# One correlation product per block: Q-K products summed on GpSimd behind a half-swap by DMA, and the Q and K transforms moved within the period

**Trace summary.** One profiled execution on the slowest core, in us unless ns is written; L12 is line 12 of the kernel. 1 busy time (PEld: TensorE's weight loads), 2 busy tenths in 40 slices (PEclk: granted clock), 3 DMA queues, 4 the chain that ended last, 5 costly groups with the idle time before them and its releaser, 6 DMA issues.

```text
span 1399.8 us, 22993 instructions
## 1 busy us (share of the span) xinstructions
PE 1287.2 (92%) x7344; PEld 1069.7 (76%) x7344; DVE 997.9 (71%) x2211; ACT 723.5 (52%) x1401; POOL 592.1 (42%) x567
## 2 busy tenths in 40 slices
PE   3589999999999998568999999999999999999976
PEld 2467777787777786457888888888888888888864
DVE  3788888888888884278577667756775686668541
ACT  5755555555555531166555555555554564556421
POOL 2554554555545442143344334434443444335300
PEclk8899999999999998799999999999999999999996
DMA  6323333322222211322011001110111011101000
GB/s 237 100 68 91 92 106 111 98 83 83 83 83 83 85 51 45 122 92 90 17 60 58 33 30 60 45 45 30 60 45 45 30 60 45 45 30 62 0 16 30
DMA packets 42682, 92.63 MB, mean 66 GB/s; under 512 B 4753, under 2 KB 22289, under 8 KB 42641
## 3 DMA queue, kind: packets, MB, share of 16 engines
q1 hardware_dynamic: 42640, 92.11, 20.5%
HBM read 62.67 MB, written 16.78 MB: 57 GB/s over the span
## 4 chain that ended last, share of the span: by engine, by line
PE 33%; DVE 12%; issue 8%; ACT 3%; POOL 2%; DVEq 0%; DMA 0%; POOLq 0%; ACTq 0%
PE ps_f L83 5%; PE ps_f L85 5%; PE ps_f L84 5%; PE ps_t L1502 5%; DVE neg_row_max L1338 4%; PE ps_o L83 3%; PE ps_o L85 3%; PE ps_o L84 3%; PE ps_s L83 2%; DVE probs_t_lo L1352 2%; PE ps_s L84 2%; PE ps_s L85 2%; DVE bn L1304 1%; DVE x L1360 1%; ACT probs L1207 1%
## 5 line engine op out<-in xcount | busy, mean ns | idle before, releaser
L1130 POOL TENSOR_SCALAR probs<-probs,row_inv,tanh_gates 128x1024 f32<-128x1024 f32 x128 | 154.2, 1205 | 244.6 <-DVE row_inv L1345 239.4
L1338 DVE TENSOR_REDUCE neg_row_max<-ps_s 128x1 f32<-128x1024 f32 x128 | 155.3, 1213 | 73.2 <-PE ps_s L85 71.9
L1207 ACT ACTIVATE probs<-ps_s,neg_row_max 128x1024 f32<-128x1024 f32 x128 | 143.4, 1121 | 64.5 <-DVE neg_row_max L1338 64.4
L1352 DVE TENSOR_TENSOR probs_t_lo<-ps_t,probs_t_hi 128x512 fp32r<-128x512 f32 x256 | 164.0, 682 | 16.0 <-ACT probs_t_hi L1216 16.0
L1216 ACT ACTIVATE probs_t_hi<-ps_t 128x512 fp32r<-128x512 f32 x256 | 138.5, 594 | 45.6 <-PE ps_t L1502 45.6
L83 PE MATMUL ps_o<-probs_t_hi,v_t_lo 128*128 128x256 f32 x512 | 152.5, 298 | 5.0 <-DVE x L1360 4.4
L1502 PE MATMUL ps_t<-ident,probs 128*128 128x128 f32 x1024 | 139.3, 276 | 16.6 <-DVE probs_t_lo L1352 8.7
L1502 PEld LDWEIGHTS ps_t<-ident,probs 128*128 128x128 f32 x1024 | 116.0, 140 | 49.8 <-POOL probs L1130 18.1
L85 PE MATMUL ps_o<-probs_t_hi,v_t_hi 128*128 128x256 f32 x512 | 145.5, 284 | 0.0
L84 PE MATMUL ps_o<-probs_t_lo,v_t_hi 128*128 128x256 f32 x512 | 145.5, 284 | 0.0
L83 PE MATMUL ps_s<-q_hi,c_lo 128*128 128x512 f32 x256 | 106.1, 414 | 16.5 <-POOL q_lo L1114 15.8
(11 more groups left out here) (208 smaller groups left out, 3318.7 us busy)
## 6 DMA issues: line engine op xcount, KB each, us to landing
x_ln<-in_x SPq DMA_DIRECT2D x16, 512.0 KB, 3.3
ctx<-in_ctx SPq DMA_DIRECT2D x16, 512.0 KB, 4.2
x_res<-in_x SPq DMA_DIRECT2D x16, 512.0 KB, 4.1
x_dram<-x SPq DMA_DIRECT2D x16, 512.0 KB, 2.9
x2in<-x_dram SPq DMA_DIRECT2D x16, 512.0 KB, 3.2
ctx_stage<-in_ctx SPq DMA_DIRECT2D x16, 512.0 KB, 4.2
ctx_stage<-in_ctx_t SPq DMA_DIRECT2D x16, 512.0 KB, 3.7
out<-z SPq DMA_DIRECT2D x16, 512.0 KB, 2.7
```

The lines of the kernel that those rows point to most:

```text
L1130: nc.gpsimd.tensor_scalar(pr[n % 2][:, :], pr[n % 2][:, :], rinv[:, n:n + 1], tg[:, 0:1], ALU.mult, ALU.mult).then_inc(prob_r, 1)
L1207: nc.scalar.activation(pr[n % 2][:, :], ps_s[n % 2][:, :], ACT.Exp, bias=nmx[:, n:n + 1], accum_out=rsum[:, n:n + 1]).then_inc(exp_r, 1)
L1338: nc.vector.tensor_reduce(nmx[:, n:n + 1], ps_s[n % 2][:, :], AX.X, ALU.max, negate=True).then_inc(max_r, 1)
L1352: nc.vector.tensor_tensor(ptl[g % 2][part], ps_t[h][:, :].rearrange("p (k t) -> p k t", t=P), pth[g % 2][part].bitcast(FP), ALU.subtract). ...
```

**Starting point.**

- median of three runs: 1396.51 us (1396.18 to 1398.8)
- profiled execution: 1401.53 us, span 1399.8 us
- TensorE busy: 1287.2 us (92%)
- VectorE busy: 997.9 us (71%)
- ScalarE busy: 723.5 us (52%)
- GpSimd busy: 592.1 us (42%)

**Reference program.**

```python
# per head and channel, over the 128 positions of a block
qf = jnp.fft.fft(q, axis=2)          # q = layernorm(x)
kf = jnp.fft.fft(k, axis=2)          # k = v = ctx
corr = jnp.fft.ifft(qf * jnp.conj(kf), axis=2).real
w, idx = jax.lax.top_k(corr.transpose(0, 1, 3, 2), 9)
w = jax.nn.softmax(w, axis=-1)
for i in range(9):
    g = jnp.minimum(idx[:, :, None, :, i] + pos, L - 1)
    out = out + w[:, :, None, :, i] * jnp.take_along_axis(v, g, axis=2)
x = x + tanh(g_xattn[0]) * out
x = x + tanh(g_ffn[0]) * routed_lora_ffn(layernorm(x))   # 1024x1024, 8 experts of rank 16
x = x + tanh(g_xattn[1]) * attention(ctx, layernorm(x), ctx)
x = x + tanh(g_ffn[1]) * clamped_lora_ffn(layernorm(x))
```

**Change tried.** VectorE makes one product of Q's transform with the negated imaginary parts and one with the real parts, each over the full block. The first product's halves are exchanged by two DMAs into `ew`, GpSimd adds them to the second, and one product per group follows. The four part products of a half become two of double size, over stacked tiles. On every engine the order within the period changes: Q's transform of block b+2 and the copies of the transposed y of block b come at the end of the period, K's transforms come ahead of the inverses, `x2_step` comes a period later, and the loads of the context and of x come a period earlier in the queue. The diff is cut; renamed tiles, semaphores and setup are left out.

```diff
-    ca = 2.0 / L * np.concatenate([np.cos(cyc), np.cos(cyc)])
-    ca[0] = 1.0 / L
-    ca[L // 2] = alt / L
-    cb = 2.0 / L * np.concatenate([-np.sin(cyc), np.sin(cyc)])
-    cb[0] = cb[L // 2] = 0.0
+    co = 2.0 / L * np.concatenate([np.cos(cyc), np.sin(cyc)])
+    co[0] = 1.0 / L
+    co[L // 2] = alt / L
...
-        vr = [sb(f"v_re_{s}", [P, D]) for s in range(2)]
-        vi = [sb(f"v_im_{s}", [P, D]) for s in range(2)]
-        vn = [sb(f"v_re_nyq_{s}", [P, D]) for s in range(2)]
-        kc, ks = sb("k_cyc", [P, D]), sb("k_cyc_swapped", [P, D])
-        c1, c2 = sb("corr_a_less_8", [P, D]), sb("corr_b_less_9", [P, D])
...
+        vr, vi, vn = ([v[s][:, n, :] for s in range(2)] for n in range(3))
+        z1, z2 = sb("z_re_k_re", [P, 2, D]), sb("k_im_z_im", [P, 2, D])
+        zr, kr2, ki2, zi = z1[:, 0, :], z1[:, 1, :], z2[:, 0, :], z2[:, 1, :]
+        c1, c2 = sb("corr_less_8", [P, D]), sb("prod_im_less_9", [P, D])
...
-                sp.dma_start(kc[0:P // 2, :], vr[s][0:P // 2, :]).then_inc(vr_copied, 16)
-                sp.dma_start(ks[P // 2:P, :], vr[s][0:P // 2, :]).then_inc(vr_copied, 16)
+                sp.dma_start(kr2[0:P // 2, :], vr[s][0:P // 2, :]).then_inc(vr_copied, 16)
 
             def spread_vi(b, s):
                 sp.wait_ge(vi_sb, b + 1)
-                sp.dma_start(kc[P // 2:P, :], ks[0:P // 2, :]).then_inc(vi_copied, 16)
-                sp.dma_start(vn[s][0:1, :], ks[0:1, :]).then_inc(vi_copied, 16)
+                sp.dma_start(ki2[P // 2:P, :], vi[s][0:P // 2, :]).then_inc(vi_copied, 16)
+                sp.wait_ge(vn_sb, b + 1)
+                sp.dma_start(kr2[P // 2:P, :], vn[s][0:P // 2, :]).then_inc(vr_copied, 16)
+
+            def swap_u(b):
+                sp.wait_ge(prod_u, b + 1)
+                sp.nop(nofuse=True)
+                if over(b, 1):
+                    sp.wait_ge(diff_r, 2 * b)
+                sp.dma_start(ew[0:P // 2, :], c2[P // 2:P, :]).then_inc(u_swapped, 16)
+                sp.dma_start(ew[P // 2:P, :], c2[0:P // 2, :]).then_inc(u_swapped, 16)
...
+                if has(b + 1):
+                    swap_u(b + 1)
...
+                if has(b + 3):
+                    load_c(b + 3)
+                    load_xq(b + 3)
...
+            def spectrum(b, h):
+                pool.wait_ge(u_swapped, 32 * (b + 1))
+                pool.wait_ge(prod_t, b + 1)
+                nc.gpsimd.tensor_tensor(c1[:, cols(h)], c1[:, cols(h)], ew[:, cols(h)], ALU.add).then_inc(spec_r, 1)
...
             def period(b, s):
+                if has(b + 1):
+                    spectrum(b + 1, 0)
+                    spectrum(b + 1, 1)
...
+                    act.wait_ge(setup_dve, 6)
+                nc.scalar.activation(vi[s], ps_b[:, :], ACT.Copy, scale=not_first[:, 0:1]).then_inc(vi_sb, 1)
+                nc.scalar.activation(vn[s][0:1, :], ps_b[0:1, :], ACT.Copy).then_inc(vn_sb, 1)
+                nc.scalar.activation(ki2[0:P // 2, :], ps_b[0:P // 2, :], ACT.Copy,
+                                     scale=minus_not_first[0:P // 2, 0:1]).then_inc(ki2_sb, 1)
...
-                if has(b + 2):
-                    x_ln(b + 2)
-                if has(b - 1):
-                    router_exp(b - 1)
-                if has(b + 2):
-                    q_high(b + 2)
                 if has(b + 1):
                     corr_exp(b + 1, 0)
                     corr_exp(b + 1, 1)
                 if has(b - 1):
-                    ht_out(b - 1)
+                    router_exp(b - 1)
+                if has(b + 2):
+                    x_ln(b + 2)
+                    q_high(b + 2)
                 if has(b + 2):
                     vr_out(b + 2, s)
                 if at(b, -1):
                     split_weights((SPLITS_AT[0], SPLITS_AT[1]))
                 if has(b + 2):
                     vi_out(b + 2, s)
+                if has(b - 1):
+                    ht_out(b - 1)
                 if at(b, -2):
                     split_weights((0, SPLITS_AT[0]))
                 if has(b):
                     x1_ln(b)
+                    yt_out(b, 0)
+                    yt_out(b, 1)
                 if has(b + 1):
                     scale_w(b + 1, 0)
                     scale_w(b + 1, 1)
...
-            def products(b):
+            def product_im(b):
                 dve.wait_ge(q_mm, b + 1)
+                dve.wait_ge(vi_copied, 16 * (b + 1))
+                dve.wait_ge(ki2_sb, b + 1)
+                if over(b, 1):
+                    dve.wait_ge(diff_r, 2 * b)
+                nc.vector.tensor_tensor(c2[:, :], ps_a[:, :], ki2, ALU.mult).then_inc(prod_u, 1)
+
+            def product_re(b):
                 dve.wait_ge(vr_copied, 32 * (b + 1))
-                dve.wait_ge(vi_copied, 32 * (b + 1))
                 if over(b, 1):
                     dve.wait_ge(wt_mm, 2 * b)
-                for h in range(2):
-                    nc.vector.tensor_tensor(c1[:, cols(h)], ps_a[:, cols(h)], kc[:, cols(h)],
-                                            ALU.mult).then_inc(prod_ab, 1)
-                    nc.vector.tensor_tensor(c2[:, cols(h)], ps_a[:, cols(h)], ks[:, cols(h)],
-                                            ALU.mult).then_inc(prod_ab, 1)
+                nc.vector.tensor_tensor(c1[:, :], ps_a[:, :], kr2, ALU.mult).then_inc(prod_t, 1)
...
-                re, im = ps_b[:, cols(0)], ps_b[:, cols(1)]
-                nc.vector.tensor_tensor(zr[:, cols(h)], re, vr[s][:, cols(h)], ALU.mult)
-                nc.vector.tensor_tensor(kc[:, cols(h)], im, vi[s][:, cols(h)], ALU.mult).then_inc(part_r, 1)
-                nc.vector.tensor_tensor(zi[:, cols(h)], im, vn[s][:, cols(h)], ALU.mult)
-                nc.vector.tensor_tensor(ks[:, cols(h)], re, vi[s][:, cols(h)], ALU.mult).then_inc(part_r, 1)
+                both = ps_b[:, :].rearrange("p (n c) -> p n c", n=2)
+                nc.vector.tensor_tensor(z1[:, :, cols(h)], both, v[s][:, 0:2, cols(h)], ALU.mult).then_inc(part_r, 1)
+                nc.vector.tensor_tensor(z2[:, :, cols(h)], both, v[s][:, 1:3, cols(h)], ALU.mult).then_inc(part_r, 1)
...
+                if has(b + 1):
+                    product_im(b + 1)
+                if has(b - 2):
+                    x2_step(b - 2)
+                if has(b + 1):
+                    product_re(b + 1)
+                if at(b, -1):
+                    split_weights((0, SPLITS_AT[0]))
                 if has(b):
                     wt_low(b, 0)
                     wt_low(b, 1)
-                if has(b + 1):
-                    products(b + 1)
                 if has(b):
                     parts(b, s, 0)
                 if has(b - 1):
@@ -742,6 +766,11 @@
                 if has(b + 1):
                     neg_max(b + 1, 0)
                     neg_max(b + 1, 1)
+                if has(b):
+                    parts(b, s, 1)
+                if has(b + 1):
+                    top_8(b + 1, 0)
+                    top_8(b + 1, 1)
                 if has(b - 1):
                     inverse_exp_sum(b - 1)
                     keep_probs()
@@ -750,13 +779,6 @@
                     expert_weights()
                     weigh_h(b - 1)
                 if has(b + 1):
-                    top_8(b + 1, 0)
-                if has(b):
-                    parts(b, s, 1)
-                if has(b - 1):
-                    ht_low(b - 1)
-                if has(b + 1):
-                    top_8(b + 1, 1)
                     less_8(0)
                 if has(b):
                     x1_half(b, 0)
@@ -766,6 +788,8 @@
                 if has(b):
                     x1_half(b, 1)
                     x1_half_stats(b, 1)
+                if has(b - 1):
+                    ht_low(b - 1)
                 if has(b + 1):
                     ninth(0)
                     ninth(1)
@@ -773,15 +797,15 @@
                     top_sums()
                     inverse_sums()
                     less_9(1)
-                if has(b - 1):
-                    x2_step(b - 1)
-                if at(b, -2):
-                    split_weights((0, SPLITS_AT[0]))
+                if has(b):
+                    yt_low(b, 0)
+                    yt_low(b, 1)
                 if at(b, -1):
                     split_weights((SPLITS_AT[0], len(SPLITS)))
                     dve.wait_ge(stage_lo, len(SPLITS))
 
             periods(dve, period)
+            x2_step(B - 1)
 
...
                     for g in blocks(h):
-                        nc.tensor.matmul(ps_a[:, blk(g)], c1[:, blk(g)], cst[:, CORR_A - N_SPLIT, :],
-                                         start=True, stop=False)
-                        ins = nc.tensor.matmul(ps_a[:, blk(g)], c2[:, blk(g)], cst[:, CORR_B - N_SPLIT, :],
-                                               start=False, stop=True)
+                        ins = nc.tensor.matmul(ps_a[:, blk(g)], c1[:, blk(g)], cst[:, CORR - N_SPLIT, :],
+                                               start=True, stop=True)
...
-                if has(b + 1):
```

(109 more changed lines are left out.)

**After the run.** The kernel now needs 1.0% more time.

The changed kernel takes 1412.62 us (median of five, 1410.61 to 1413.14) against 1398.51 us for the kernel before on the same chip: a ratio of 1.0101, 95% interval 1.0086 to 1.0116. It is slower by 14 us; 1383 us was forecast. The kernels of the experiments ran beside the kernel before in two later groups of runs, where that took 1400.57 us (first four experiments) and 1401.18 us (last two); kernels of different groups are therefore compared by their ratios to it.

The account below looks back on a forecast made before the run. The prediction took TensorE to bound the kernel: 28 us saved by fewer correlation products, less 14 us of new waits, leaves 14 us of gain, so 1383 us, range 1369 to 1403 us.

Parts of the forecast that it names:

- TensorE bounds the kernel: Whole block: TensorE, busy 98.40 of 100 us, sets the time; dropping eight correlation products saves 1.76 us a block, 28 us.
- These waits are 0.9 us a block: New TensorE waits for late z sums, scaled weights and layer norm of x1, overlapping: 0.9 us a block, 14 us in all.
- ahead of the first inverse, forecast at a half: GpSimd's sum behind the swap delays its queue, so the z sums reach the inverse about half a microsecond late.
- forecast without a size: Layer norm of x1 has only three FFN groups between the second inverse and the transposes of y; no size given.
- The scaled weights, forecast 0.8 us late: Weights scaled behind the copies of transposed y: the second half is ready about 0.8 us after TensorE wants it.
- The length of the swap: Exchange of product halves by DMA ahead of GpSimd's sum: named as a delay to GpSimd's queue, with no time given.
- The way to the other side: Loop from product and swap through GpSimd to transposes exceeds TensorE's shortened work by 2.3 us: 1405 us; slower over 0.2%: 0.18.
- hardly changes: VectorE's work: four half-width products become two full ones, eight part products become four of double size, so almost no change.

**Why the prediction was wrong.**

**The main cause.** A block used to last as long as TensorE's work, 31.91 us. The change took that work down to about 30.15 us (31.91 less eight products of 0.22), but lengthened a loop around the block that TensorE's work had hidden: from the transposes of y over TensorE's order to the weights' spectrum, over VectorE's order to the statistics of x1, and over the layer norm back to the transposes. By the timelines that loop needed 29.5 us before (7.53, 19.21, and 2.79 until the first half of y was ready) and needs 32.8 us after (10.53, 20.08 and 2.21), and so it sets the time.

Two parts of the change lengthen it. The rank-16 products and the first FFN group, 1.4 us each, now stand between the transposes and the weights' spectrum, and TensorE's leg is 3.0 us longer. Beside it, from the same transposes, Q's transform, the product, the swap and GpSimd's sum lead to the correlation. That path came last: TensorE waited 0.46 us for the sum ahead of the correlation and 0.44 us more within it (2.14 us to the next product, 1.70 where nothing is waited for). The second half of the weights' spectrum stands behind the correlation, so VectorE waited 1.36 us for it, and its leg grew by 0.87 us.

The two paths differ by only 0.9 us, so shortening one alone gives at most that. Letting the swap land ahead of the other transfers gave nearly all of it: 31.98 us a block, and 1.0004 of the kernel before where the changed kernel took 1.0101. Without the swap's wait, blocks took 32.2 us where TensorE kept its full clock, but most took 33.7 at a reduced clock, and the kernel 1.012 of before. With TensorE's two pieces alone put back it took 1.0153, since the path through the swap was still the last and the transposes stood 0.57 us longer behind the rank-16 products. With both done it took 0.9937, or 31.27 us a block.

**"TensorE bounds the kernel; eight products fewer are 1.76 us a block, 28 us in all."** Right about the work, wrong about the limit. TensorE's instructions fell from 7344 to 7088 and its busy share from 98.4% to 92.9%. The forecast took a full engine for a limit that would stay one, and counted waits on top of its work; the loop had only 2.4 us of slack and should have been summed first.

**"These waits are 0.9 us a block."** This is the term that failed. A block of 32.86 us less 30.15 us of work are 2.7 us. The trace has 0.9 us ahead of the first inverse, forecast at a half; 0.7 us ahead of the transposes of y and 0.3 us between their halves, forecast without a size; and 0.9 us ahead of and within the correlation, which the forecast did not name. These waits are what the loop leaves over, not costs that add to TensorE's work: with the swap's wait removed, the one ahead of the transposes grew to 2.0 us. The scaled weights, forecast 0.8 us late, were on time, but only because the moved pieces filled the time: with the pieces put back and no swap wait TensorE waited for them, 0.54 and 0.44 us, and its leg became 1.0 us shorter and not 2.8.

**The length of the swap.** The forecast named the swap and gave it no time of its own. From the end of the product to the sum it took 5.34 us (350.93 to 356.27), more than VectorE and GpSimd together spend on the two products and the sum it joins (1.22, 1.21 and 2.51 us). The later of its two transfers landed up to 4.7 us after its issue, while a store and a load of 512 KB issued just behind it shared the engines. Letting the swap land first made that 3.8 us and gave 1400.96 us, the time of the kernel before, with a block of 31.98 us. So 0.8 to 0.9 us a block of the loss were traffic, and without them the change comes out even: TensorE's 1.76 us still lie behind the loop. The Trainium skill, "DMA: Bandwidth & Descriptors", section "Anatomy of one DMA", gives about 2.0 us fixed plus the bytes over 436 GB/s, for transfers issued by GpSimd; by that an estimate for 256 KB is 2.6 us. The medians here, for SyncE's queue, are both longer: 3.4 us with the traffic held back and 3.8 us with it.

**The way to the other side.** The prediction named a loop of product, swap, sum, context, z sums, inverse, layer norm and transposes, and 1405 us. That a loop would set the time was right. That it runs down GpSimd's queue to the inverse was not: x1 was computed the moment VectorE's replacements were done (342.51), some 0.7 us after the inverse had ended (341.76), and with no sum on GpSimd at all the kernel still took 1.0116 of before. GpSimd's order cost something all the same, in another way. With the mean of x and the context's low part ahead of the sums the kernel took 1.0054 of before, about half the loss: VectorE's three small router operations then took 3.33 us and not 4.45, because they met GpSimd's operations later in their course. In every timeline of the changed order the VectorE leg is 14.3 to 14.5 us plus these operations and its wait for the second half of the spectrum. That VectorE's amount of work "hardly changes" was true, and hid that its order, 19 us with hardly a gap, was a leg of the loop.

**Fill and drain.** Blocks are not the whole difference. In the profiled executions x1's first statistics come 5.4 us later (76.12 and 81.49), the 13 blocks that follow add 12.3 us (414.84 and 427.16), and from there to the first statistics of the second half 7.1 us come back (92.77 and 85.65), with work moved out of the last periods: 10.6 us in all. What the medians differ by beyond that was not traced.

**What stays open.** Without the swap's wait and with TensorE's pieces put back, a block takes 31.27 us, not the 30.15 us of TensorE's work. By its timeline the loop is again the limit, with VectorE's 19.5 us, of which 4.94 us are the three small operations; a shorter VectorE leg, or an order that keeps GpSimd away from them, was not tried. The runs that leave the exchange out show only what its wait costs.

**What to carry to other kernels.**

In a kernel pipelined over blocks, an engine at 98% hides every loop that is a little shorter than its work; before taking work off it, sum the loops leg by leg from the timeline, each engine in its own order, and set the gain against the slack of the longest. Moving work into the wait for a transfer lengthens whatever loop runs through the place it was moved to. Where two paths of nearly one length run side by side, shortening one of them gives at most their difference; the other has to be shortened too. And a short transfer that others wait for can be worth issuing alone: holding a store and a load back until it had landed gave back 0.8 to 0.9 us a block here.

**What the runs showed of the hardware.**

Taking a wait away did not make the kernel faster (1.012 of before, against 1.0101). With the swap's wait gone, TensorE's waits gathered into one of 2.0 us ahead of the transposes. In the 4 us behind it the granted clock was 0.60 to 0.76 in four of six blocks, between the levels of 1.2 and 2.4 GHz, and such blocks took 33.7 us; in the other two it stayed at 1.00, and they took 32.2. What decides between them no run shows. In the changed kernel, with waits of 0.5 to 0.9 us spread over the block, the clock stayed at 1.00.

A VectorE product of 15 elements a partition took 2.28 us, because GpSimd was at work. VectorE's and GpSimd's timelines of the changed kernel:

```profile
334.86 2.28 DVE L711 TENSOR_TENSOR p_kept<-p_kept,p_exp 128x15 f32<-128x15 f32 x1
```

```profile
334.75 2.36 POOL L334 TENSOR_TENSOR q_lo<-x_ln,q_hi 128x1024 fp32r<-128x1024 f32 x1
```

They end within 0.03 us of each other (337.14 and 337.11). In the drain of the first half, where GpSimd had no operation, the same product took 0.18 us:

```profile
531.30 0.18 DVE L711 TENSOR_TENSOR p_kept<-p_kept,p_exp 128x15 f32<-128x15 f32 x1
```

The Trainium skill, "SBUF — State Buffer", section "SBUF: two separate sides", says that a VectorE operation with two SBUF inputs and a GpSimd operation that reads SBUF exclude each other for a whole instruction; the trace agrees. With the two small operations beside it, this product took 0.69 us in the drain and 4.45 us in the loop (4.37 us before the change), so some 3.7 us of every block's VectorE leg are waits for GpSimd's operations, before and after alike.
